# A decoder block on one core: late normalisations moved to ScalarE, deviations by pairs, a gate half moved between the carries

## What was changed

It has five parts. The last two pairs of token tiles get their factor in one operation of two columns each. The second normalisation of tiles 9 to 15 is done by ScalarE, with a factor and a shift, where GpSimd did all sixteen; GpSimd makes the shifts, and its first low part waits for the search's first cast. In the scan the next step's input product is issued ahead of the powers, the turned context comes one step later, and the turned powers are written to the other half of the partitions. The gate halves between the carries stand at levels 0, 1, 3, 4, 5 and 6, where they stood at 0, 1, 4, 5 and 6, so one half fewer is left behind the first state output.

```diff
--- before.py
+++ after.py
@@ -68,7 +68,7 @@
     EARLY_ROWS = 3
     LAST_THIRD = (8, 10, 12)
     SECOND_LATER = 2
-    SECOND_LAST = 6
+    SECOND_BY_ACT = 9
     CENTRE_UNIT = -4
     TURN_UNIT = 5
     THROUGH_UNIT = 6
@@ -368,7 +368,7 @@
         product("cd", 0)
         product("ctx", 1)
         product("w1", 3)
-        CARRY_GATES = {0: [(0, 0)], 1: [(0, 1)], 4: [(1, 0)], 5: [(1, 1)], 6: [(2, 0)]}
+        CARRY_GATES = {0: [(0, 0)], 1: [(0, 1)], 3: [(1, 0)], 4: [(1, 1)], 5: [(2, 0)], 6: [(2, 1)]}
         TABLES_AT = {11: (0, 1), 12: (3,), 18: (2,), 23: (8, 9)}
         TABLES_FIRST = {19: (4, 5), 20: (6, 7)}
         GATE_UNITS = {-1: (4, 5), 2: (6,), 3: (7,)}
@@ -548,7 +548,7 @@
             sem(n) for n in ("kf_made", "kh_made", "kl_made", "ks_in", "sel_made", "vb_made", "vb_init")]
         KS_IN = 16 * 3 * (PR // KC)
         ln_stats, ln_var, ln_pool, ln_scale = sem("ln_stats"), sem("ln_var"), sem("ln_pool"), sem("ln_scale")
-        ln3_shift, ln1_out, ln2_out = sem("ln3_shift"), sem("ln1_out"), sem("ln2_out")
+        ln3_shift, ln1_out, ln2_out, ln2_shift = sem("ln3_shift"), sem("ln1_out"), sem("ln2_out"), sem("ln2_shift")
         ln3_out, ln3_out_dve, ln3_root = sem("ln3_out"), sem("ln3_out_dve"), sem("ln3_root")
         step_made = sem("step_made")
         q_hi, qs_in = sem("q_hi"), [sem("qs_in0"), sem("qs_in1")]
@@ -836,8 +836,8 @@
                 at = slice(k, k + width)
                 pool.wait_ge(ln_var, k + width)
                 link(pool.tensor_scalar(var_eps[:, at].unsqueeze(2), mean_var[:, at, 1:2], EPS, None, ALU.add))
-                pool.tensor_tensor(rstd[:, at], var_eps[:, at], neg_half[:, 0:width], ALU.pow).then_inc(ln_pool, 1)
-                scaled[0] += 1
+                pool.tensor_tensor(rstd[:, at], var_eps[:, at], neg_half[:, 0:width], ALU.pow).then_inc(ln_pool, width)
+                scaled[0] += width
                 pool.wait_ge(ln_pool, scaled[0])
                 if shifted:
                     pool.tensor_scalar(shift[:, k:k + 1], mean_var[:, k, 0:1], rstd[:, k:k + 1], -1.0,
@@ -847,6 +847,11 @@
                 k = norm_at[2, t]
                 pool.tensor_scalar(X[:, t, 0:D], X[:, t, 0:D], mean_var[:, k, 0:1], rstd[:, k:k + 1],
                                    ALU.subtract, ALU.mult).then_inc(ln2_out, 1)
+
+            def second_shift(t):
+                k = norm_at[2, t]
+                pool.tensor_scalar(shift[:, k:k + 1], mean_var[:, k, 0:1], rstd[:, k:k + 1], -1.0,
+                                   ALU.mult, ALU.mult).then_inc(ln2_shift, 1)
 
             for g in UNITS:
                 n = block_of(g, "x1t")
@@ -862,13 +867,18 @@
                 if g == RAW_UNIT:
                     queries_over(pool)
                     pool.memset(WUR[:, :, :, F + 2 * FR:FP], 0.0).then_inc(wu_zero, 1)
-                for t in Z2_AT.get(g, ()):
-                    scale(norm_at[2, t], shifted=False)
-                for t in Z2_AT.get(g, ()):
-                    if 0 <= t - SECOND_LATER < NT - SECOND_LAST:
+                late = Z2_AT.get(g, ())
+                if late and late[0] >= NT - TPB:
+                    scale(norm_at[2, late[0]], len(late), shifted=False)
+                else:
+                    for t in late:
+                        scale(norm_at[2, t], shifted=False)
+                for t in late:
+                    if 0 <= t - SECOND_LATER < SECOND_BY_ACT:
                         second_normalise(t - SECOND_LATER)
-            for t in range(NT - SECOND_LAST, NT):
-                second_normalise(t)
+                for t in late:
+                    if t >= SECOND_BY_ACT:
+                        second_shift(t)
             phase2_over(pool)
 
             def up_low(g):
@@ -890,6 +900,7 @@
 
             pool.wait_ge(stack_masks, 1)
             pool.iota(row_id[:], pattern=[[1, NT], [NT, P]], base=0, channel_multiplier=0).then_inc(rows_ready, 1)
+            pool.wait_ge(high_made, 1)
             up_low(0)
             down_low(0)
             down_low(1)
@@ -944,7 +955,7 @@
                                bias=b_in_c[NS:P, :]).then_inc(sem_moved(("u", n)), 1)
                 m = POWERS[n]
                 wait_filled(act, ("tw", m))
-                act.activation(TW[:, n + 1, :], bank[5][0:NS, 0:NS], ACT.Copy).then_inc(moved[5], 1)
+                act.activation(TW[:, n + 1, :], bank[5][NS:P, 0:NS], ACT.Copy).then_inc(moved[5], 1)
                 if n == 1:
                     whole(WG, wg_s, wg_in)
 
@@ -962,10 +973,11 @@
                                ACT.Copy).then_inc(odd_out, 1)
                 m = POWER_AT[j]
                 wait_filled(act, ("tw", m))
-                act.activation(TW[:, 5 + j, :], bank[5][0:NS, 0:NS], ACT.Copy).then_inc(moved[5], 1)
+                act.activation(TW[:, 5 + j, :], bank[5][NS:P, 0:NS], ACT.Copy).then_inc(moved[5], 1)
                 if j == 1:
                     wait_filled(act, "cd")
                     act.activation(cdt_s[:], bank[0][:, 0:D], ACT.Copy).then_inc(moved[0], 1)
+                if j == 2:
                     wait_filled(act, "ctx")
                     last = act.activation(ctd_s[:], bank[1][:, 0:KC * P].rearrange("p (c n) -> p c n", c=KC), ACT.Copy)
                     last.then_inc(moved[1], 1)
@@ -997,7 +1009,6 @@
             wait_moved(act, ("carry", len(LEVELS) - 1))
             act.activation(HU[0:NS, :].rearrange("p (b i c) -> p b i c", b=B, i=L)[:, :, 0, :], HS[:, :, 0:CH],
                            ACT.Copy).then_inc(h_start, 1)
-            gate_out(2)
             gate_out(3)
 
             def normalise(which, t):
@@ -1120,11 +1131,23 @@
                     wait_filled(act, "wrw")
                     act.activation(WO[:, :, D:RW], bank_of("wrw")[:, 0:KC * E].rearrange("p (c e) -> p c e", c=KC),
                                    ACT.Copy).then_inc(sem_moved("wrw"), 1)
+            def second_normalise(t):
+                k = norm_at[2, t]
+                act.wait_ge(ln2_shift, t - SECOND_BY_ACT + 1)
+                act.activation(X[:, t, 0:D], X[:, t, 0:D], ACT.Identity, bias=shift[:, k:k + 1], scale=rstd[:, k:k + 1])\
+                    .then_inc(ln2_out, 1)
+
             up_high(0, 0, 0)
+            for t in range(SECOND_BY_ACT, NT - TPB):
+                second_normalise(t)
             up_high(0, 0, 1)
             up_high(0, 1, 0)
+            second_normalise(NT - TPB)
+            second_normalise(NT - TPB + 1)
             exponentials(0)
             exponentials(1)
+            second_normalise(NT - TPB + 2)
+            second_normalise(NT - TPB + 3)
             act.activation(warm[:], half_mask[:, 0:1], ACT.Sign)
             act.wait_ge(s2_made, 1)
             act.activation(X[:, :, D:RW], S2[:], ACT.Copy).then_inc(routed_made, 1)
@@ -1278,7 +1301,7 @@
                     pe.matmul(o[0:NS, 0:width * NS], TW[:, l, :], rhs, start=True, stop=True).then_inc(filled[4], 1)
                 if m < 256:
                     o = turn(("tw", m))
-                    pe.matmul(o[0:NS, 0:NS], own, TW[:, l, :], start=True, stop=True).then_inc(filled[5], 1)
+                    pe.matmul(o[NS:P, 0:NS], own, TW[:, l, :], start=True, stop=True).then_inc(filled[5], 1)
 
 
             def x_transposed(n):
@@ -1309,12 +1332,14 @@
                     (both(WIN, ALLP, c, ALLP), (XH[:, n, c], XL[:, n, c])) for c in range(KC)
                 ]).then_inc(sem_filled(("u", n)), 1)
                 power(POWERS[n])
-            def scan_constants():
+            def output_weights_turned():
                 pe.wait_ge(cd_in, 32)
                 o = turn("cd")
                 for c in range(KC):
                     last = pe.transpose(o[:, c * P:(c + 1) * P], cd_s[:, c, :], ident[:])
                 last.then_inc(filled[0], 1)
+
+            def context_turned():
                 pe.wait_ge(kv_in, 80)
                 o = turn("ctx")
                 for c in range(KC):
@@ -1344,19 +1369,25 @@
 
             pe.wait_ge(zb_made, 1)
             pe.wait_ge(w_hi, 2)
-            for j in range(L // 2):
+            def step_inputs(j):
                 o = turn(("step", j))
                 if j > 1:
                     pe.wait_ge(odd_out, j - 1)
-                states = o[:, 0:B * CH]
-                pe.matmul(states, zb_s[NS:P, :], hu4[NS:P, :, 2 * j + 1, :], start=True, stop=False)
+                pe.matmul(o[:, 0:B * CH], zb_s[NS:P, :], hu4[NS:P, :, 2 * j + 1, :], start=True, stop=False)
+
+            step_inputs(0)
+            for j in range(L // 2):
                 if j:
                     wait_moved(pe, ("step", j - 1))
-                pe.matmul(states, ab2_s[:], hu4[:, :, 2 * j, :], start=False, stop=True)\
+                pe.matmul(bank_of(("step", j))[:, 0:B * CH], ab2_s[:], hu4[:, :, 2 * j, :], start=False, stop=True)\
                     .then_inc(sem_filled(("step", j)), 1)
+                if j + 1 < L // 2:
+                    step_inputs(j + 1)
                 power(POWER_AT[j])
                 if j == 1:
```

(5 more changed lines are left out.)

## What the kernel has to compute

```python
# x: (2, 1024, 256), ctx: (2, 64, 256); D = 256, state 64, E = 8
u = x @ W_in + b_in
gate = sigmoid(x @ W_gate + b_gate)
h_t = h_{t-1} @ A + u_t @ Bm                       # scan over 1024 steps
y = (hs @ C.T + u @ D.T) * gate
x = layernorm(x + y @ W_out + b_out)
Q, K, V = x @ Wq + bq, ctx @ Wk + bk, ctx @ Wv + bv
x = layernorm(x + softmax(Q K^T / 4) V @ Wo + bo)   # 16 heads
S = softmax(x @ Wr + br)
G, idx = top_k(S.T, 256)                           # per expert, 256 tokens
mid = silu(x[idx] @ W_up[e // 2] + b_up[e // 2])
out = mid @ W_down[e] + b_down[e]
x = layernorm(x + zeros.at[idx].add(G * out))
```

## Where the time went without the edit

| | before |
|---|---|
| median of 3 runs | 287.99 us |
| profiled execution, its own time | 287.88 us |
| its span | 286.1 us |
| TensorE (PE) busy | 237.0 us, 83% of the span |
| VectorE (DVE) busy | 190.3 us, 67% |
| ScalarE (ACT) busy | 152.7 us, 53% |
| GpSimd (POOL) busy | 141.2 us, 49% |
| chain that ended last, by engine | PE 53%, DVE 21%, ACT 9%, issue 6%, DMA 5%, POOL 4% |

### Its profile

The page is one execution under the profiler, slowest core; times in us unless marked ns, Lnnn a source line. Parts: engine busy times, 40 slices in busy tenths (PEclk is TensorE's granted clock), DMA queues, the critical chain, the costliest instruction groups (busy, mean ns, idle before and its releaser), DMA issues.

```text
span 286.1 us, 5399 instructions
## 1 busy us (share of the span) xinstructions
PE 237.0 (83%) x1847; PEld 180.8 (63%) x1847; DVE 190.3 (67%) x565; ACT 152.7 (53%) x314; POOL 141.2 (49%) x213
## 2 busy tenths in 40 slices
PE   7999899899999899988994111279999999999990
PEld 3756557666565564656673011238999999999880
DVE  1753567257867678786677888743665777775594
ACT  3643522544287844545512477403577879874363
POOL 6869823722525330256497999057764241444000
PEclk9999999999999999999999555555999999999996
DMA  6971040008139291755920089824349375431755
GB/s 180 305 141 39 1 103 11 0 2 187 33 76 199 57 197 29 145 132 146 293 61 1 3 285 360 282 56 108 105 74 257 113 147 117 69 38 19 197 190 220
DMA packets 33676, 35.61 MB, mean 124 GB/s; under 512 B 10610, under 2 KB 25970, under 8 KB 33394
## 3 DMA queue, kind: packets, MB, share of 16 engines
q1 hardware_dynamic: 30130, 30.90, 39.5%
q0 software_dynamic: 2784, 4.00, 8.6%
q10 hardware_dynamic: 736, 0.38, 0.5%
HBM read 18.16 MB, written 8.19 MB: 92 GB/s over the span
## 4 chain that ended last, share of the span: by engine, by line
PE 53%; DVE 21%; ACT 9%; issue 6%; DMA 5%; POOL 4%; DVEq 0%; SPq 0%; POOLq 0%
PE bank L1251 10%; PE bank L1746 6%; PE bank L1449 4%; DVE junk L2111 3%; PE bank L1340 3%; PE bank L1537 3%; PE bank L1501 3%; PE bank L1432 3%; PE bank L1417 2%; PE bank L1510 2%; DMA X<-in_x 2%; DVE NMF L1966 2%; PE bank L1490 2%; ACT bank L1168 2%; POOL rstd L839 1%
## 5 line engine op out<-in xcount | busy, mean ns | idle before, releaser
L911 POOL DMA_INDIRECT summed_rows<-OUT,idx x14 | 21.8, 1555 | 33.9 <-DVE OUT L2229 31.6
L838 POOL TENSOR_SCALAR var_eps<-mean_var 128x1 f32<-128x1 f32 x32 | 7.3, 227 | 58.3 <-DVE mean_var L1959 57.5
L1251 PE MATMUL bank<-FTH,WUH 128*128 128x256 f32 x94 | 27.7, 295 | 0.1
L1251 PE MATMUL bank<-FTL,WUH 128*128 128x256 f32 x94 | 26.9, 287 | 0.0
L1251 PE MATMUL bank<-FTH,WUL 128*128 128x256 f32 x94 | 26.9, 286 | 0.0
L1168 ACT ACTIVATE bank<-bank,b_up_c 128x256 f32<-128x256 f32 (+1 forms) x48 | 19.5, 446 | 13.7 <-PE bank L1251 13.6
L1746 PE MATMUL bank<-WDH,MH 128*128 128x256 f32 x80 | 23.2, 291 | 1.3 <-DVE ML L2243 1.3
L1966 DVE TENSOR_REDUCE NMF<-bank 128x8 f32<-128x512 f32 x32 | 21.1, 679 | 4.1 <-PE bank L1464 4.1
L901 POOL DMA_INDIRECT XG<-routed_rows,idx x16 | 15.9, 993 | 13.9 <-DVE idx L2205 9.3
L1746 PE MATMUL bank<-WDH,ML 128*128 128x256 f32 x80 | 22.6, 282 | 0.0
L1746 PE MATMUL bank<-WDL,MH 128*128 128x256 f32 x80 | 22.5, 282 | 0.0
(11 more groups left out here) (357 smaller groups left out, 693.5 us busy)
## 6 DMA issues: line engine op xcount, KB each, us to landing
WDR<-in_L_ffn_W_down SPq DMA_DIRECT2D x8, 640.0 KB
QS<-QH SPq DMA_DIRECT2D x32, 128.0 KB, 2.9
WUR<-in_L_ffn_W_up SPq DMA_DIRECT2D x4, 682.0 KB, 5.2
routed_rows<-X SPq DMA_DIRECT2D x2, 1056.0 KB, 10.2
X<-in_x SPq DMA_DIRECT2D x4, 512.0 KB, 5.0
QS<-QL SPq DMA_DIRECT2D x16, 128.0 KB, 2.7
summed_rows<-X SPq DMA_DIRECT2D x2, 1024.0 KB, 6.0
Y<-summed_rows SPq DMA_DIRECT2D x8, 256.0 KB, 4.7
```

Source lines behind the costliest of these rows:

```text
L911: pool.indirect_dma_start(summed, bass.IndirectOffsetOnAxis(ap=idx[:, 2 * e + h:2 * e + h + 1].bitcast(U32), axis=0), OUT[:, (2 * e + h) % ...
L1251: last = pe.matmul(o, a, b, start=(n == 0), stop=(n == 3 * len(pairs) - 1))
```

## Timing with the edit

The kernel now needs 0.65% less time.

The changed kernel took 286.20 us (median of 7 runs, 285.86 to 286.91), the kernel before 288.16 us (7 runs beside it). The ratio is 0.9935, with a 95% interval of 0.9921 to 0.9949: faster by 0.5 to 0.8%.

A forecast was written before the change was run, and what follows sets the result against it. The prediction saw TensorE's chain through nine gate matmuls and VectorE's wait for GpSimd's last scale factor as the bounds; about 0.6 and 0.7 us net gave 1.3 to 1.5 us, so 286.5 us, range 285.3 to 287.9.

The forecast's parts named there:

- The gate half: Behind the scan's last carry: one gate half moved into TensorE's idle gap saves 0.69 us, costs 0.1, net about 0.6 us.
- The attention stage passes savings on: Attention, mostly bound by TensorE, should pass on the net gain of about 0.6 us from ahead of it.
- The scan's order and the powers: In the scan on TensorE: same matmuls in a row, counted as nothing; at most 0.3 us where two small power products overlap.
- The factors by pairs: End of attention: by pairs, with GpSimd free of normalisations, the last factor comes some 0.9 us earlier; 0.1 us allowed.
- ScalarE's seven normalisations: After attention's second exponential: two normalisations of 0.6 us on ScalarE exceed its slack and take back 0.2 us.
- What lies beside the search is free: GpSimd's six late normalisations and low halves of the weights beside the search: its rounds don't wait for them, no cost.

## Review

### Why the prediction was right, and which terms were off

The forecast was 286.5 us within 285.3 to 287.9 us, faster by 1.3 to 1.5 us; measured were 286.20 us and a ratio of 0.9935 (0.9921 to 0.9949), 1.9 us less. The main cause is the one it named, work taken off the path at two places: 0.7 us of gate matmuls behind the scan, and 1.1 us between attention's last statistics and the search. A third part, 0.6 us in the scan, it had counted as nothing, and 0.5 us was given back late, which it had not seen. That the total came so close is in part luck, for the misses pulled both ways: against the 1.3 us net of the terms the traces have 2.1 us, with 0.1 us more at the gate half, 0.4 more at the end of attention, 0.6 more in the scan, 0.5 less behind the first gather, and 0.3 more in three other stretches that no step explains.

**The gate half (forecast 0.6 us net).** A gate half taken out from behind the last carry and put into a carry where TensorE idled was forecast to save 0.69 us and cost 0.1. It saved 0.68 to 0.71 us net: the stretch from the first carry to the mixer's output is 17.81 us against 18.49, and 18.52 with the half alone put back. The gap behind the fourth carry held a half whole: that carry and the next start 1.45 us apart with and without it. From the first carry to the first state output it took 12.93 us, before 12.90.

**The attention stage passes savings on.** It did: from the mixer's output to the last mean it takes 110.12 us in both kernels, and with the half put back behind the state output 110.08 us.

**The scan's order and the powers (forecast nothing, at most 0.3 us).** This step failed in its size. From the first step to the first carry the time fell from 7.34 to 6.75 us. The argument, that TensorE gets the same matmuls in a row, held for neither part. The two small products of a step, each with 64 rows and 64 columns of weights, ran one behind the other when both wrote to partitions 0 to 63 (0.37 us for both) and ran together when one of them wrote to 64 to 127 (0.26 us). Three of the four pairs stand where the next product follows at once, which makes 0.33 us; with the old order and the products side by side the stretch took 6.99 us, 0.35 us less than before. The Trainium skill, "TensorEngine Tiling (Array Packing)", section "Key Properties", says that different tiles of the array can load weights and multiply in parallel; by its section "Tile-to-Partition Mapping" the two outputs belong to two tiles of 64 by 64. The trace agrees: the starts lie 0.01 us apart, 0.17 us before. That this part arrived in the total is not shown: with the turned powers back on partitions 0 to 63 and the new order kept, the ratio was 0.9919 (0.9899 to 0.9939), 0.16% below the changed kernel's. The remaining 0.24 us belong to the order: 0.14 us to the turned operands that now stand in two different steps, 0.10 us to the last step.

**The factors by pairs (forecast 0.9 us).** From the last mean to the last logits it takes 1.41 us against 2.23, so the factors, with GpSimd free of the normalisations, brought 0.82 us: the term was sound. With the late factors one tile at a time and all else as changed, the last mean was followed by the first count after 5.39 us, with pairs after 4.77: 0.62 us are the pairs' own. A power of two columns takes 0.71 us and one of a single column 0.57, so that the allowance of 0.1 us was nearly right.

**ScalarE's seven normalisations (forecast a loss of 0.2 us).** This term had the wrong sign. They cost nothing. ScalarE idled 0.48 us ahead of its first count in both kernels. On the contrary, moving them was worth 0.62 us with the pairs in place, by three pieces that the forecast had left out or put elsewhere: with all of them on GpSimd the logits came 0.07 us later, the add of the router's bias took 0.44 instead of 0.19 us, and the first cast 0.52 instead of 0.23 us. The row of the add, 0.45 us beside GpSimd's normalisation where the same add took 0.19 us two us earlier, was in the trace before. Pairs and normalisations each undone alone cost 0.62 us, but both changes together saved 1.08 us, not 1.24: the first cast was not hit in the kernel before (0.23 us, not 0.52), and the logits gained 0.82 us where the two undone alone lost 0.61 and 0.07. The Trainium skill, "SBUF — State Buffer", section "SBUF: two separate sides", says that VectorE, in a mode with two ports or with two inputs in SBUF, and GpSimd share one pair of ports, that the first comer holds it for a whole instruction, and that the other is blocked. The traces agree in part. The adds, with two inputs in SBUF, grew beside GpSimd's normalisation; but the one that started 0.15 us into a normalisation of 1.23 us took 0.44 us and ended 0.64 us ahead of it, and in the kernel before the first cast ran in its usual 0.23 us in the middle of one. What set the added 0.25 and 0.29 us was not isolated.

**What lies beside the search is free.** This held up to the first gather: 27.16 against 27.18 us. The step that failed is the silent one, that all behind it would move along. From the first gather to the last scatter the changed kernel takes 75.35 us against 74.81, and this although TensorE came back from 1.2 to 2.4 GHz 10.2 us after the first gather, 1.1 us sooner than before. VectorE's first subtraction of weights (WUL) stands 0.43 us closer to the first gather; that the sooner clock brought it there fits the traces, but was not tested by itself. That subtraction caught a gather (2.12 us instead of 0.95, 0.76 us more than in the kernel before), the scatters that followed fell into the next subtractions, the two longest also into a comparison of 1.28 us behind them (2.67 and 3.20 us instead of 1.55), and since each expert's scatters wait for the last ones to land, the delay lived to the end. The gather ended 0.82 us after the subtraction, and so within 0.02 us did the longer gather of six other profiles, wherever it had been issued: it was held until the subtraction ended. With that first subtraction given to GpSimd, every scatter took 1.54 to 1.63 us and the stretch 74.76 us. The same section of the Trainium skill says of GpSimd's transfers that their descriptors cannot be written while VectorE runs an operation in a mode with two ports. These subtractions have two inputs in SBUF, and whether they run in such a mode no run here shows; that they hold the transfers the traces do show: five kernels, the changed one among them, have a gather longer by 0.9 us or more and scatters of 2.5 us and more; in the kernel before and in the one with all normalisations on GpSimd a gather is longer by 0.4 to 0.5 us, and no scatter takes more than 1.64 us.

**What stays open.** How long after the first gather TensorE's clock rises differs from profile to profile (9.8 to 12.0 us) and its cause was not isolated. The wait that holds GpSimd's first low part until the first cast was not undone alone. The total times hardly resolve single parts: the five kernels with one part undone have ratios of 0.9919 to 0.9962, against 0.9935 (0.9921 to 0.9949) with all of them, and the kernel with the powers back on the same partitions has the lowest.

### What to carry to other kernels

A saving in front of a stage that runs as one chain can arrive whole, as it did here, but look at what fires behind it at a pace of its own: GpSimd's gathers and scatters kept theirs while TensorE and VectorE moved, and a collision that had been small took back a quarter of the gain. Two small products, each with 64 rows and 64 columns of weights, are worth placing on different halves of the output partitions: it shortened the stretch by 0.35 us, though the totals did not show it. And when an engine's row shows two durations for the same operation, look at what ran beside the longer one: it can be a contention that can be moved away.

### What the runs showed of the hardware

- Two fp32 products of 64 by 64 by 64 with outputs on different partition halves start 0.01 us apart, and the next product 0.26 us after them; on the same half 0.17 us apart, and the next 0.37 us after the first.
- A power to -1/2 on GpSimd of 128x1 takes 0.57 us, of 128x2 0.71 us.
- A gather that GpSimd issues 0.45 us into a VectorE subtraction of two SBUF tensors (1.75 us) takes 2.12 us instead of 0.95, a scatter 0.36 us into one of 1.48 us takes 2.55 instead of 1.55 us. The gather ended 0.80 to 0.83 us after the subtraction in all seven profiles that have one, the scatters 1.41 to 1.43 us after it where nothing else held them. Operations of VectorE with an operand in PSUM had no such effect in these traces: in the changed kernel the gather at 198.30, issued 0.46 us into one of 0.69 us, took 0.94 us.
- VectorE's add of 128x32 takes 0.19 us, and 0.44 to 0.45 us when it starts 0.15 us into a normalisation of 128x256 by GpSimd.
- The clock granted to TensorE went from 2.4 to 1.2 GHz at about 154.7 us in the changed kernel and at 158.4 us before, after TensorE had ended the products of attention at 152.2 and at 153.7 us; it rose again 10.2 and 11.3 us after the first gather, while TensorE multiplied without a pause.
